# Attention values with V's features stationary and one normaliser per batch, in a fused two-layer kernel

### What is the reference?

```python
x = x + attn(layernorm(x))
# attn: x = rmsnorm(x); q, k, v = heads of x @ Wq, x @ Wkv  (16 heads of 64 features)
q, k = head_rmsnorm(q), head_rmsnorm(k)
sim = einsum('bhid,bhjd->bhij', q, k)
sim = tanh(sim / 50) * 50 * 64 ** -0.5
attn = softmax(sim, axis=-1)
out = einsum('bhij,bhjd->bhid', attn, v)
return out.reshape(b, n, 1024) @ Wo
```

### What was edited?

The stationary and the moving side of `a_values` change places: 64 features of V are loaded, and 256 queries of probabilities move, so the outputs come out with features on the partitions, the two heads of a pair on the two halves. The column of ones goes. VectorE copies the unscaled outputs from PSUM into `aoT`, where `a_out` reads them, and `a_turn_out` goes. A new GpSimd step `a_add` adds the two key chunks of each pair's probabilities; ScalarE's tanh of the pair three later waits for it. At the end of a batch `a_sums` (TensorE) sums the keys of all 16 heads into one bank, VectorE takes one reciprocal, `a_share` (TensorE) spreads each head's reciprocal over 64 partitions, and VectorE multiplies the outputs in four pieces. The order tables are rearranged, and a pass has 14 `warm` steps. On GpSimd, steps follow the table of VectorE. The core of the diff, with the ends of the two mixtures from the TensorE table first:

```diff
-    m_down:0,5 m_up:0,7 m_down:0,6 m_up:0,8 a_values:7 m_down:0,7 a_turn:1 a_turn_out:0 a_turn_out:1 m_down:0,8
-    a_turn:0+ a_turn_out:2 a_turn_out:3 m_down:1,6 m_up:1,15 a_out:1 m_down:1,7
+    m_down:0,6 a_values:6 m_up:0,8 a_values:7 m_down:0,7 a_turn:1 a_sums:0 m_down:0,8 a_share:0 a_out:0
+    a_values:15 m_up:1,14 a_turn:0+ a_sums:1 m_down:1,6 a_share:1 m_up:1,15 a_out:1 m_down:1,7
...
-        ao = raw[:, :, 0:INNER]
+        key_sums = [None] * HP
+        halves = sb("key_sums", [P, HALF, 2 * SEQ])
+        for g in range(HP):
+            key_sums[g] = halves[:, g, :] if g < HALF else raw[:, g % HALF // 2, g % 2 * 512:g % 2 * 512 + 512]
+        pick = sb("pick", [P, 4, 32])
+        spread = sb("spread", [P, 2, P])
+        quarter = sb("quarter", [P, 4])
...
         pT = sb("pT", [P, 3, 2, 2, SEQ])
+        share = pT[:, 2, 0, 0, :]
         sq = pT[:, 0:2, :, :, :].rearrange("p a b c d -> p a (b c d)")
-        V_COLS = 2 * H * (DH + 1)
-        vx_flat = sb("vx", [P, V_COLS + P - (DH + 1)])
-        vx = vx_flat[:, 0:V_COLS].rearrange("p (t h d) -> p t h d", t=2, h=H)
+        vx = sb("vx", [P, 2, H, DH])
...
+            def a_add(i, g):
+
+                pool.wait_ge(p_ready.sem, p_ready.at(i, g + 1))
+                pool.tensor_tensor(key_sums[g % HP].rearrange("p (e q) -> p e q", e=2), pT[:, g % 3, :, 0, :],
+                                   pT[:, g % 3, :, 1, :], ALU.add).then_inc(keys_added.sem, 1)
...
                 b, j = g // HP, g % HP
                 pe.wait_ge(p_ready.sem, p_ready.at(i, g + 1))
                 if j:
-                    pe.wait_ge(o_normed.sem, o_normed.at(i, g))
-                for qc in range(2):
+                    pe.wait_ge(o_kept.sem, o_kept.at(i, g))
+                for kc in range(2):
                     for e in range(2):
-                        c0 = (qc * 2 + e) * P
-                        for kc in range(2):
-                            v0 = (kc * H + 2 * j + e) * (DH + 1)
-                            last = pe.matmul(bank(A_OUT)[:, c0:c0 + P], pT[:, g % 3, e, kc, qc * P:qc * P + P],
-                                             vx_flat[:, v0:v0 + P], start=(kc == 0), stop=(kc == 1))
+                        last = pe.matmul(bank(A_OUT)[e * DH:e * DH + DH, 0:SEQ], vx[:, kc, 2 * j + e, :],
+                                         pT[:, g % 3, e, kc, :], start=(kc == 0), stop=(kc == 1))
                 last.then_inc(o_psum.sem, 1)
 
-            def a_turn_out(i, t):
-                b = t // 2
-                if t % 2 == 0:
-                    pe.wait_ge(o_normed.sem, o_normed.at(i, HP * (b + 1)))
-                    pe.wait_ge(tanh_done.sem, tanh_done.at(i, HP * (b + 1)))
-                for j in range(HP):
-                    last = pe.transpose(bank(t % 2 * 2 + j // 4)[:, j % 4 * P:j % 4 * P + P],
-                                        ao[:, t % 2, j * P:j * P + P], ident[:, :])
-                last.then_inc(aoT_psum.sem, 1)
+            def a_sums(i, b):
+
+
+                pe.wait_ge(keys_added.sem, keys_added.at(i, HP * (b + 1)))
+                pe.wait_ge(tanh_done.sem, tanh_done.at(i, HP * (b + 1)))
+                for n in range(4):
+                    for strip in range(HALF):
+                        e = n % 2
+                        last = pe.matmul(bank(0)[32 * strip:32 * strip + 32, 0:SEQ], pick[:, n, :],
+                                         key_sums[HALF * (n // 2) + strip][:, e * SEQ:e * SEQ + SEQ],
+                                         start=(n == 0), stop=(n == 3))
+                last.then_inc(sums_psum.sem, 1)
+
+            def a_share(i, b):
+
+                pe.wait_ge(share_ready.sem, share_ready.at(i, b + 1))
+                for n in range(2):
+                    for strip in range(HALF):
+                        rows = slice(32 * strip, 32 * strip + 32)
+                        last = pe.matmul(bank(strip)[:, n * SEQ:n * SEQ + SEQ], spread[rows, n, :], share[rows, :],
+                                         start=True, stop=True)
+                        if n:
+                            last.then_inc(share_psum.sem, 1)
 
             def a_out(i, b):
 
-                for t in (2 * b, 2 * b + 1):
-                    pe.wait_ge(aoT_act.sem, aoT_act.at(i, t + 1))
-                    pe.wait_ge(aoT_dve.sem, aoT_dve.at(i, t + 1))
-                    for j in range(HP):
-                        last = pe.matmul(bank(A_OUT)[:, t % 2 * D:t % 2 * D + D], aoT[:, t % 2, j * P:j * P + P],
-                                         WF[:, C_WO + j * D:C_WO + j * D + D], start=(j == 0), stop=(j == HP - 1))
+                for t in range(2):
+                    for n in range(HP):
+                        strip, j = n // 2, n // 2 + HALF * (n % 2)
+                        if t == 0 and n % 2 == 0:
+                            pe.wait_ge(o_scaled.sem, o_scaled.at(i, HALF * b + strip + 1))
+                        last = pe.matmul(bank(A_OUT)[:, t * D:t * D + D], aoT[:, t, j * P:j * P + P],
+                                         WF[:, C_WO + j * D:C_WO + j * D + D], start=(n == 0), stop=(n == HP - 1))
                 last.then_inc(wo_psum.sem, 1)
...
                 if g % HP >= 3:
                     act.wait_ge(o_psum.sem, o_psum.at(i, g - 2))
+                    act.wait_ge(keys_added.sem, keys_added.at(i, g - 2))
                 act.activation(pT[:, g % 3].rearrange("p a b c -> p (a b c)"), banks(2 * (g % 2), 2), ACT.Tanh,
...
-            def a_turn_out(i, t):
-                act.wait_ge(aoT_psum.sem, aoT_psum.at(i, t + 1))
-                act.activation(aoT[:, t % 2, 0:512], bank(t % 2 * 2), ACT.Copy).then_inc(aoT_act.sem, 1)
...
             def a_values(i, g):
                 j = g % HP
-                o = bank(A_OUT).rearrange("p (m d) -> p m d", d=P)
                 dve.wait_ge(o_psum.sem, o_psum.at(i, g + 1))
-                link(chain_a, i, dve.reciprocal(rd_a[:, g % 2, :], o[:, :, DH]))
-                dve.tensor_tensor(ao[:, :, j * P:j * P + P].rearrange("p q (e d) -> p q e d", e=2),
-                                  o[:, :, 0:DH].rearrange("p (q e) d -> p q e d", e=2),
-                                  rd_a[:, g % 2, :].rearrange("p (q e) -> p q e", e=2).unsqueeze(3).broadcast_to([P, 2, 2, DH]),
-                                  ALU.mult).then_inc(o_normed.sem, 1)
-
-            def a_turn_out(i, t):
-                dve.wait_ge(aoT_psum.sem, aoT_psum.at(i, t + 1))
-                dve.tensor_copy(aoT[:, t % 2, 512:1024], bank(t % 2 * 2 + 1)).then_inc(aoT_dve.sem, 1)
+                dve.tensor_copy(aoT[:, :, j * P:j * P + P], bank(A_OUT, SEQ).rearrange("p (t q) -> p t q", t=2)).then_inc(o_kept.sem, 1)
+
+            def a_sums(i, b):
+                dve.wait_ge(sums_psum.sem, sums_psum.at(i, b + 1))
+                dve.reciprocal(share, bank(0, SEQ)).then_inc(share_ready.sem, 1)
+
+            def a_share(i, b):
+
+                dve.wait_ge(o_kept.sem, o_kept.at(i, HP * (b + 1)))
+                for strip in range(HALF):
+                    v = aoT.rearrange("p t (n s q) -> p n s t q", n=2, s=HALF)[:, :, strip]
+                    dve.wait_ge(share_psum.sem, share_psum.at(i, HALF * b + strip + 1))
+                    dve.tensor_tensor(v, v, bank(strip).rearrange("p (n t q) -> p n t q", n=2, t=2), ALU.mult)\
+                       .then_inc(o_scaled.sem, 1)
...
-            dve.memset(vx_flat[:, V_COLS:], 0.0)
-            dve.memset(vx[:, :, :, DH:DH + 1], 1.0).then_inc(o_normed.sem, 1)
+            dve.memset(pick[:, :, :], 0.0).then_inc(pick_ready, 1)
+            dve.wait_ge(pick_ready, 1)
+            for n in range(4):
+                dve.memset(pick[:, n, n::4], 1.0).then_inc(pick_ready, 1)
+            dve.wait_ge(ident_ready, 1)
+            dve.tensor_reduce(quarter[:, :], ident[:, :].rearrange("p (s r) -> p r s", s=4)[:, 0:4, :], AX_X, ALU.add)\
+               .then_inc(spread_ready, 1)
+            dve.wait_ge(spread_ready, 1)
+            dve.tensor_copy(spread[:, :, :].rearrange("p n (e d) -> p (n e) d", e=2),
+                            quarter[:, :].unsqueeze(2).broadcast_to([P, 4, DH])).then_inc(spread_ready, 1)
```

More of the change, by code:

```diff
@@ L92 @@
 PE_ORDER = """
[L93 to L97, removed]
@@ L98 @@
-    m_down:0,2 a_values:4 m_up:0,4 a_scores:7 m_down:0,3 m_up:0,5 a_values:5 m_down:0,4 m_up:0,6 a_values:6
-    m_down:0,5 m_up:0,7 m_down:0,6 m_up:0,8 a_values:7 m_down:0,7 a_turn:1 a_turn_out:0 a_turn_out:1 m_down:0,8
-    a_out:0 a_qk:1,0,0 l_turn_x a_qk:1,0,1 warm:1,1 a_qk:1,1,0 l_project a_qk:1,1,1 l_scores:0 l_scores:1
-    warm:1,7 a_v:2 warm:1,2 a_v:3 warm:1,4 warm:1,6 warm:1,5 a_pairs:1,0,0 warm:1,3 l_turn:0 warm:1,0
-    a_pairs:1,0,1 l_values:0 l_turn:1 a_pairs:1,1,0 l_values:1 l_out a_pairs:1,1,1 warm:2,2 warm:2,1 warm:2,3
@@ L103 @@
[L103 to L106, removed]
-    a_turn:0+ a_turn_out:2 a_turn_out:3 m_down:1,6 m_up:1,15 a_out:1 m_down:1,7
```

(65 more changed lines are left out.)

### What does the profiler show before the change?

The page is one execution under the profiler, slowest core; times in us unless marked ns, Lnnn a source line. Parts: engine busy times, 40 slices in busy tenths (PEclk is TensorE's granted clock), DMA queues, the critical chain, the costliest instruction groups (busy, mean ns, idle before and its releaser), DMA issues.

```text
span 3042.0 us, 50846 instructions
## 1 busy us (share of the span) xinstructions
PE 2919.0 (96%) x20128; PEld 2436.2 (80%) x20128; DVE 2172.6 (71%) x5559; ACT 1449.9 (48%) x2369; POOL 487.1 (16%) x246
## 2 busy tenths in 40 slices
PE   5899999999999999999999999999999999999977
PEld 4688888887888888888887888888888887888855
DVE  5477777767777677777767777677777767777665
ACT  3455554445445355454445545355454445545322
POOL 1212111101111012111111111012111111111000
PEclk9999999999999999999999999999999999999979
DMA  2000000000000000000000000000000000000000
GB/s 104 4 1 3 6 3 6 3 1 6 3 6 3 6 1 3 6 3 6 3 1 6 3 6 3 6 1 3 6 3 6 3 1 6 3 6 1 5 1 4
DMA packets 19404, 19.28 MB, mean 6 GB/s; under 512 B 1120, under 2 KB 17888, under 8 KB 19040
## 3 DMA queue, kind: packets, MB, share of 16 engines
q1 hardware_dynamic: 19168, 16.03, 1.6%
HBM read 11.84 MB, written 4.19 MB: 5 GB/s over the span
## 4 chain that ended last, share of the span: by engine, by line
PE 73%; DVE 16%; POOL 5%; ACT 3%; issue 3%; DMA 0%; SPq 0%; POOLq 0%; DVEq 0%; ACTq 0%
PE PS L508 24%; PE PS L589 16%; PE PS L754 11%; PE PS L574 8%; POOL rn L480 3%; PE PS L609 2%; PE PS L673 2%; PE PS L651 2%; PE PS L560 2%; ACT arena L844 2%; PE PS L660 2%; POOL prs L485 1%; PE PS L627 1%; DVE arena L977 1%; DVE ss L964 1%
## 5 line engine op out<-in xcount | busy, mean ns | idle before, releaser
L911 ACT ACTIVATE arena<-PS 128x512 f32<-128x512 f32 x400 | 238.7, 597 | 773.7 <-PE PS L508 773.7
L589 PEld LDWEIGHTS PS<-vx,pT 128*128 128x128 f32 x4096 | 488.1, 192 | 39.6 <-issue 20.9
L589 PE MATMUL PS<-vx,pT 128*128 128x128 f32 x4096 | 505.9, 276 | 5.7 <-DVE arena L986 3.3
L1184 DVE SCALAR_TENSOR_TENSOR arena<-arena,PS 128x512 f32<-128x512 f32 x400 | 274.0, 685 | 271.3 <-ACT arena L911 269.5
L754 PEld LDWEIGHTS PS<-WF,arena 128*128 128x128 f32 x3200 | 385.4, 192 | 42.8 <-issue 33.7
L754 PE MATMUL PS<-WF,arena 128*128 128x128 f32 x3200 | 410.6, 278 | 3.3 <-DVE xr L1205 1.7
L480 POOL TENSOR_TENSOR rn<-ss,half_neg 128x16 f32<-128x16 f32 x128 | 372.0, 2932 | 167.3 <-DVE ss L965 167.3
L508 PE MATMUL PS<-xTh,WH 128*128 128x512 f32 x864 | 379.5, 439 | 7.5 <-DVE arena L1184 6.7
L485 POOL TENSOR_TENSOR prs<-parg,half_neg 128x8 f32<-128x8 f32 (+1 forms) x64 | 74.5, 1164 | 1855.7 <-DVE parg L1070 961.6
L821 ACT ACTIVATE pT<-PS 128x1024 f32<-128x1024 f32 x256 | 258.4, 1022 | 189.4 <-PE PS L574 189.4
L508 PE MATMUL PS<-xTl,WH 128*128 128x512 f32 x864 | 344.5, 399 | 0.0
(11 more groups left out here) (149 smaller groups left out, 4537.9 us busy)
## 6 DMA issues: line engine op xcount, KB each, us to landing
xin<-in_x SPq DMA_DIRECT2D x32, 128.0 KB, 2.1
out_x<-xr SPq DMA_DIRECT2D x16, 256.0 KB, 2.3
arena<-in_wr SPq DMA_DIRECT2D x7, 512.0 KB, 6.0
WF<-in_wf SPq DMA_DIRECT2D x1, 2240.0 KB, 14.3
arena<-in_wr SPq DMA_DIRECT2D x2, 578.0 KB, 7.0
arena<-in_wr SPq DMA_DIRECT2D x1, 196.0 KB, 7.4
arena<-in_wr SPq DMA_DIRECT2D x1, 144.0 KB, 5.8
VEC<-in_vec SPq DMA_DIRECT2D x1, 128.0 KB, 3.4
```

The costliest lines, as they stand in the source:

```text
L589: last = pe.matmul(bank(A_OUT)[:, c0:c0 + P], pT[:, g % 3, e, kc, qc * P:qc * P + P], vx_flat[:, v0:v0 + P], start=(kc == 0), stop=(kc == 1))
L911: act.activation(th[:, s % 2, :], bank(B_TWO), ACT.Tanh, scale=0.5).then_inc(m.th_ready.sem, 1)
L1184: dve.scalar_tensor_tensor(gated[:, s % 2, :], th[:, s % 2, :], 1.0, bank(B_TWO), ALU.add, ALU.mult)\
```

### How long did it take before?

| | before |
|---|---|
| median of 3 runs | 3045.8 us (3045.78 to 3048.3) |
| profiled execution | 3043.77 us |
| its span | 3042.0 us |
| PE busy | 2919.0 us (96%) |
| DVE busy | 2172.6 us (71%) |
| ACT busy | 1449.9 us (48%) |
| POOL busy | 487.1 us (16%) |
| mean granted TensorE clock | 0.99 |

### What did the forecast say?

TensorE was taken to bound the kernel where the change acts. 12 - 2.4 (sums and spreading less transposes) - 1 (VectorE's chain) = 8.6 us per pass, times 16 = 138 us, gave 2908 us, range 2860 to 2975.

### Did it help?

Change in run time: -1.9%.

| | before | after |
|---|---|---|
| median of 4 runs | 3047.05 us (3045.78 to 3048.58) | 2989.77 us (2987.91 to 2992.68) |
| ratio, 95% interval | | 0.9813 (0.980 to 0.9826) |
| profiled execution, its span | 3043.77, 3042.0 us | 2988.97, 2987.1 us |
| one pass in the steady part | 182.7 us | 178.6 us |

The kernel became 57 us faster, 1.9%; 138 us had been forecast, and the time lies outside the range. The pass times are the distances between successive ends of the second layer's residual sum; the prediction's "about 188 us" is the length of four windows that together are longer than a pass. Fifteen such distances gained 4.1 us each; the stretch ahead of the first, with the setup, became 6.7 us longer (177.6 us before, 184.3 us after).

What follows compares the result with a forecast made beforehand.

Steps and rivals of the forecast that it cites:

- about 188 us: Length of each 512-token pass, taken from the profile of the kernel before.
- TensorE bounds the mixtures, and a call of the values becomes 0.75 us shorter: Mixture stretches: TensorE busy 45.75 of 46 and 71.65 of 72 us; an a_values call falls from 1.78 to 0.95-1.06 us.
- the rival, that two halves do not run at once: In a_values: four matmuls take 1.88 us, nothing is saved, additions leave 3100 us; chance of slower 0.08.
- Sixteen calls, so 12 us per pass: All sixteen a_values calls lie in the mixture stretches, so their shortening takes 12 us off each pass.
- The transposes' 1.75 us per batch go: On TensorE, removing the transposes of the outputs saves 1.75 us per batch.
- The fewer filler matmuls and the new order count nothing: Fewer fillers in the attention stretches, which wait on other engines: counted as nothing; the new order got no term.
- GpSimd's adds fit beside the rest: GpSimd's additions of key chunks, 1.10 us each, run beside the other work.
- The normaliser costs TensorE 5.9 us per pass and exposes 1 us: Per batch, sums (1.86 us) and spreading (about 1.1) come on TensorE; VectorE's chain before a_out may expose 1 us per pass.

### Why was the prediction wrong: right on the halves, wrong on what stands around them?

The main cause of the gain is the one forecast: the values take 1.01 instead of 1.78 us per call on the engine that bounds the mixtures. Alone, in the old kernel and without any normaliser, they made it 161 us faster. The forecast was 81 us too high for two reasons: the values gave 161 us and not 192, and 104 us of this were paid back, where the forecast had 54 us. The largest single term, counted as nothing, is GpSimd's adds of the key chunks: 36.9 us. Step by step, with the parts exchanged one after another (they add up to 57 us):

| step | forecast, us | measured, us |
|---|---|---|
| values in two column halves | -192 | -161.0 |
| no transposes and their copies | -56 | -35.8 |
| new order tables, fewer warm steps | 0 | +15.7 |
| GpSimd's adds | 0 | +36.9 |
| key sums, reciprocal, spreading, multiplications | +111 | +87.4 |

- **TensorE bounds the mixtures, and a call of the values becomes 0.75 us shorter.** Right: 1.01 us per call, against 1.78. With all 128 columns filled by every matmul the kernel took 3127.9 us, 138 us more than the changed one; the rival, that two halves do not run at once, is refuted.
- **Sixteen calls, so 12 us per pass.** Too much by 2 us: 10.1 us were measured with this part alone. The prediction took the calls for independent of their neighbours. A full-array group behind a group on part of the array takes 0.2 us longer (1.59 against 1.39 us for six expert matmuls), and the change doubles such neighbours from 13 to 26 per pass; with full columns the next group went back to 1.39 us. By that count it is an estimated 2.0 us per pass with the values alone (ten more such neighbours) and 2.6 us in the whole change, a cost on TensorE that the prediction put at nothing. The chain of waits before had it to see: the values took 1.98 us right behind the scores and 1.78 us elsewhere.
- **The transposes' 1.75 us per batch go.** 1.1 us per batch went. At the end of the first mixture they had filled a wait for VectorE's addition.
- **The fewer filler matmuls and the new order count nothing.** Together they cost 15.7 us. The new order puts VectorE's split of the next batch ahead of an addition that TensorE waits for, 2.1 us of idle TensorE per pass against 0.9. Most of the longer waits replace filler, and an undisturbed pass is only 0.5 us longer (171.1 against 170.6 us); but behind that wait TensorE's granted clock fell to 1.2 GHz in four passes, 1.4 us each, and in the old order in none.
- **GpSimd's adds fit beside the rest.** This step failed. GpSimd has the room (27% busy), but an add takes 1.28 to 1.30 us, not 1.10, and a VectorE scaling of four numbers per partition that starts beside it lasts until it ends: 1.26 instead of 0.16 us, in the chain at the head of the second mixture. Without the adds the changed kernel took 2966.3 us, 23.5 us less: 1.2 us of every steady pass and 5 us of the first. Without normaliser and adds it took 36.9 us less than without the normaliser alone: 1.3 us of an undisturbed pass, 14 us of the first, and a clock that fell in 4 passes instead of 12.
- **The normaliser costs TensorE 5.9 us per pass and exposes 1 us.** The size was on the high side: without it the kernel took 2902.4 us, 5.5 us per pass less, and 6.2 us less in the passes where the clock stayed up. More of it than 1 us is VectorE's chain: with the multiplications alone left out the kernel took 2967.3 us, 1.4 us per pass less, and the 1.75 us reciprocal stands in the chain besides. But part of what leaves is refilled by the wait for the addition (2.10 us of idle TensorE), and in 12 of 15 steady passes the clock fell behind that wait, 1.2 us each.

Not settled: how much of the 15.7 us is the order and how much the eight warm steps, which were not separated; why the clock fell behind some of the 2.10 us waits and not behind others; and why the first pass without a normaliser is 14 us longer with the adds. The late starts were shown one by one in the chains, but their 2.6 us per pass is a count times 0.2 us and not a run of its own. And the parts depend on the order in which they are exchanged: the adds are 23.5 or 36.9 us. The prediction's figure of 188 us for a pass was also wrong (182.7 us), but its sum did not use it.

### What carries over to other kernels?

Packing small matmuls into halves of the array pays in proportion to the streaming it saves, but count the neighbours: here each return to the full array cost 0.2 us, so such groups belong side by side. Work handed to an idle GpSimd isn't free while VectorE has operations between SBUF tiles on the path that an add can hold up (here a scaling and a multiplication of two tensors, but not a reduction or a reciprocal); look at where they meet, not at the busy share. And before crediting work that goes from the busiest engine, ask whether it filled a wait for another one: of 3.5 us of transposes 2.2 came back. When a part is left out to price it, compare the granted clock too: without the normaliser some 14 of the saved microseconds went to a lower clock.

### What did the runs show of the hardware?

- The change to the full array costs 0.2 us after 64-row and after 64-column groups (1.59 to 1.39 us, 1.09 to 0.89 us); from the full array to a part, and from 64-row scores to 64-column values, nothing was lost (1.01 us each).
- Two 64-column halves with 256 float32 columns each run at once: a pair takes 0.51 us (a call of two pairs 1.01 us), a single full-width matmul 0.44 us (a call of four about 1.75 us).
- VectorE's 128x4 scaling took 0.16 us alone and up to 1.26 us beside a GpSimd add of 128x512, while in the same kernel operations that read PSUM kept their times (the 128x256 copy 0.42 us). Of operations between SBUF tiles, a 128x32 two-tensor multiplication went from 0.19 to 0.53 us beside an add, and a 128x4 reduction (0.19 us) and a 128x4 reciprocal (0.18 us) kept their times.
- TensorE's granted clock fell from 2.4 to 1.2 GHz for 3.4 us at a 2.10 us wait of TensorE, which was busy before and after it, in 12 of 15 passes of one kernel and in 4 of another; a fall cost 1.2 and 1.4 us.
